# A four-layer graph network: layer end and node tables in one quad-by-quad stage

**Profiler page.** One profiled execution on the slowest core, in us unless ns is written; L12 is line 12 of the kernel. 1 busy time (PEld: TensorE's weight loads), 2 busy tenths in 40 slices (PEclk: granted clock), 3 DMA queues, 4 the chain that ended last, 5 costly groups with the idle time before them and its releaser, 6 DMA issues. The chain is left out here.

```text
span 3851.7 us, 65740 instructions
## 1 busy us (share of the span) xinstructions
PE 3116.7 (81%) x17457; PEld 2169.2 (56%) x17457; DVE 2009.2 (52%) x6187; ACT 1125.3 (29%) x3699; POOL 1692.4 (44%) x1688
## 2 busy tenths in 40 slices
PE   5577777777768799999999999936777773999997
PEld 3466666666644355555555555525555562988886
DVE  5789999999720000000000000037999975777776
ACT  2333333333210000000000000027888853333332
POOL 4447777777577000000000000026777741777773
PEclk7666666666689899999999999967888876999998
DMA  9964444344147675557557655624333312455553
GB/s 304 357 198 116 115 119 120 114 116 120 44 175 253 231 288 203 197 213 274 188 200 257 233 189 196 250 57 91 76 76 77 76 40 91 135 137 139 139 137 92
DMA packets 280249, 619.27 MB, mean 161 GB/s; under 512 B 111677, under 2 KB 197235, under 8 KB 251808
## 3 DMA queue, kind: packets, MB, share of 16 engines
q1 hardware_dynamic: 196848, 449.57, 34.1%
q0 software_dynamic: 80480, 166.61, 16.3%
q10 hardware_dynamic: 2848, 2.29, 0.2%
HBM read 557.59 MB, written 60.70 MB: 161 GB/s over the span
## 5 line engine op out<-in xcount | busy, mean ns | idle before, releaser
L1421 PE MATMUL prop_p_h<-prop_ring,all_acc 128*128 128x448 f32 (+1 forms) x2520 | 954.0, 539 | 10.9 <-DMA prop_ring<-scratch_A 10.9
L1421 PEld LDWEIGHTS prop_p_h<-prop_ring,all_acc 128*128 128x128 f32 x2520 | 476.8, 190 | 469.2 <-issue 457.6
L1470 DVE SCALAR_TENSOR_TENSOR all_acc<-prop_p_h,all_acc 128x448 f32<-128x448 f32 (+1 forms) x70 | 43.5, 622 | 1168.6 <-PE prop_p_h L1421 1163.5
L379 POOL MEMSET all_acc<- 128x13312 f32 (+1 forms) x2 | 16.8, 8418 | 1288.5 <-POOLq L66 1288.5
L1634 PE MATMUL tp_p_sum<-tp_pick,tp_msg 128*128 128x128 f32 x4160 | 491.8, 278 | 68.6 <-DVE tp_msg L1589 68.6
L1634 PEld LDWEIGHTS tp_p_sum<-tp_pick,tp_msg 128*128 128x128 f32 x4160 | 474.4, 193 | 86.4 <-issue 74.0
L738 POOL DMA_INDIRECT attn_gat<-scratch_kv_rows,all_index x416 | 411.8, 990 | 251.0 <-issue 165.5
L1538 POOL DMA_INDIRECT tp_gat<-scratch_tp_rows,all_index x416 | 417.7, 1004 | 165.4 <-issue 102.3
L738 POOL DMA_INDIRECT gat_gat<-scratch_xw_rows,all_index x416 | 406.7, 978 | 183.0 <-issue 127.4
L598 POOL DMA_INDIRECT scratch_A<-matrix_add,matrix_to x416 | 407.3, 979 | 155.4 <-issue 121.5
L1500 ACT COPY all_acc<-prop_p_t 128x512 f32<-128x512 f32 (+1 forms) x70 | 37.8, 539 | 1359.6 <-PE prop_p_t L1397 1359.6
(11 more groups left out here) (257 smaller groups left out, 4908.1 us busy)
## 6 DMA issues: line engine op xcount, KB each, us to landing
prop_ring<-scratch_A SPq DMA_DIRECT2D x180, 1600.0 KB, 8.1
scratch_A<-fill_zeros SPq DMA_DIRECT2D x25, 1600.0 KB
attn_win<-scratch_q_rows SPq DMA_DIRECT2D x416, 64.0 KB
attn_key_row<-scratch_key SPq DMA_DIRECT2D x104, 256.0 KB, 4.0
prop_kept<-scratch_A SPq DMA_DIRECT2D x8, 1600.0 KB, 16.9
attn_gat<-scratch_kv_rows,all_index POOLq DMA_INDIRECT x416
scratch_A<-matrix_add,matrix_to POOLq DMA_INDIRECT x416
gat_gat<-scratch_xw_rows,all_index POOLq DMA_INDIRECT x416
```

Of the source, the lines that this page charges most:

```text
L1421: last = nc.tensor.matmul(p_chunk[n], h[:, k, :], rows[:, a:z], start=k == 0, stop=ends)
L1470: nc.vector.scalar_tensor_tensor(ht[:, a:z], p_chunk[n], 1.0 - ALPHA, x01[:, a:z], ALU.mult, ALU.add).then_inc(evacuated, 1)
```

**Starting point.**

| what | value |
|---|---|
| time, median of 3 (lowest to highest) | 3856.54 us (3852.99 to 3859.72) |
| the profiled execution's own time, its span | 3853.44 us, 3851.7 us |
| busy shares of the span | PE 81%, DVE 52%, POOL 44%, ACT 29% |
| first finish: from the first to the last scatter beside it | 1045.4 to 1096.2 us |
| second finish and graph-attention tables: last sum to the next stage's first VectorE work | 2499.4 to 2582.5 us |
| third finish and tensor-product tables, likewise | 3152.3 to 3260.3 us |
| last finish: first flip on the chain that ended last, to the span's end | 3816.9 to 3851.7 us |

**Task.**

```python
edge_index = jnp.stack([src, dst])
x = _layernorm(x + _L0_gnn_ref(x, src, dst, ...), axis=-1)              # softmax attention, 8 heads
x = _layernorm(x + _L1_gnn_ref(x, edge_index, edge_weight), axis=-1)    # 10 steps of propagation
x = _layernorm(x + _L2_gnn_ref(x, edge_index, edge_weight, ...), axis=-1)
x = _layernorm(x + _L3_gnn_ref(x, edge_index, edge_attr_9, ...), axis=-1)

# _L2_gnn_ref (graph attention): tables of xw and of its two scores; an inner normalisation at its end
xw = (x @ W).reshape(N, H, C)
a_src = jnp.sum(xw * att_src, axis=-1)
a_dst = jnp.sum(xw * att_dst, axis=-1)
...
out = jax.ops.segment_sum(msg, dst, num_segments=N).reshape(N, HC) + bias
return gamma * (out - mu) / jnp.sqrt(var + LN_EPS) + beta

# _L3_gnn_ref (tensor product): products of x with w0..w4, gathered by source, summed by destination
```

**Patch.** One function, `settle`, takes the place of `finish_layer`, `node_tables`, `gat_tables` and `tensor_tables` (those are removed whole and stand above). It runs all of a layer's end quad by quad: flip, add, mean and variance by `bn_stats`/`bn_aggr`, root (ScalarE), reciprocal and shift (VectorE), scaling into x (ScalarE), and for layers 1 and 2, in the same loop, the transposes, the products and the stores of the next tables. Weights are loaded and accumulators cleared within it, row buffers in PSUM go from four to two and their evictions are shared by VectorE (even tiles) and ScalarE (odd tiles). The last layer's output is stored quad by quad. All loops are unrolled. The tables in memory have 25 tiles in place of 28 (one more, blank, for `dst_rows`).

```diff
+class Table:
+    def __init__(self, s, width, loads, stores, clear, ready, hidden=None):
+        self.w_row = s.sb("w_row", [P, width])
+        self.width, self.loads, self.stores, self.clear, self.ready, self.hidden = (
+            width, loads, stores, clear, ready, hidden)
+def gat_table(nc, d, s):
+    H, HD = 4, 32
+    w = s.sb("w", [P, D])
+    table = Table(s, D + 2 * R, [(w[:], d.W2)], [(d.xw_rows, 0, D + R), (d.dst_rows, D + R, D + 2 * R)], None, None, w)
+    heads = table.w_row
+    for n, att in enumerate((d.att_src, d.att_dst)):
+        for h in range(H):
+            col = D + n * R + h
+            table.loads.append((heads[h * HD:(h + 1) * HD, col:col + 1], att[h, :].rearrange("(p o) -> p o", o=1)))
+    def clear(c):
+        return [nc.gpsimd.tensor_copy(heads[:, 0:D], c.ident[:]), nc.gpsimd.memset(heads[:, D:], 0.0)]
+    table.clear, table.ready = clear, lambda chain: None
+    return table
+def tensor_table(nc, d, s):
...
+    v2 = s.sb("v2", [P, 3, U])
+    table = Table(s, TPW, [], [(d.tp_rows, 0, TPW)], None, None)
+    w = table.w_row
+    sU, sV = w[:, D:D + U], w[:, D + U:].rearrange("p (n i w) -> p n i w", n=2, i=3)
+    table.loads += [(w[0:U, 0:U], d.w[0]), (w[0:U, D:D + U], d.w[1])]
+    for i in range(3):
+        comp = slice(U + i, P, 3)
+        table.loads += [(v2[comp, i, :], d.w[2]), (sV[comp, 0, i, :], d.w[3]), (sV[comp, 1, i, :], d.w[4])]
+    def clear(c):
+        return [nc.gpsimd.memset(w[:], 0.0), nc.gpsimd.memset(v2[:], 0.0)]
+    def ready(chain):
+        chain(nc.vector.tensor_scalar(w[:, 0:U], w[:, 0:U], scale[0], None, ALU.mult),
+              nc.vector.tensor_scalar(w[:, U:D].rearrange("p (w i) -> p i w", i=3), v2[:], scale[2], None, ALU.mult),
+              nc.vector.tensor_scalar(sU, sU, scale[1], None, ALU.mult),
+              *[nc.vector.tensor_scalar(sV[:, n], sV[:, n], scale[3 + n], None, ALU.mult) for n in range(2)])
+    table.clear, table.ready = clear, ready
+    return table
+def settle(nc, d, c, name, copies, divide=None, inner=None, make_table=None, out=None, scatters=(), clean=(),
+           clean_late=()):
+    with Stage(nc, name) as s:
+        Q, two = 4, range(2)
+        quads = [(k, min(k + Q, TN)) for k in range(0, TN, Q)]
+        QUADS = len(quads)
+        LAST = 1 if inner else 0
+        y = [s.sb(f"y{k}", [P, Q, D]) for k in range(3)]
+        stats = s.sb("stats", [P, TN, 6])
+        moments = s.sb("moments", [P, TN, 2])
+        std, scale, shift = (s.sb(n, [P, TN]) for n in ("std", "scale", "shift"))
+        eps = s.sb("eps", [P, 1])
+        p_y = [s.ps(f"p_y{b}", [P, Q, P]) for b in two]
+        table = make_table(nc, d, s) if make_table else None
+        if divide:
+            epsilon, heads, pattern = divide
+            den = s.sb("den", [P, Q, heads])
+            p_den = [s.ps(f"p_den{b}", [P, Q, R]) for b in two]
+        if inner:
+            bias_gamma_beta = s.sb("rows3", [P, 3, D])
+            x_beta = s.sb("x_beta", [P, TN, D])
+            params, shifted = s.sem("params"), s.sem("shifted")
+        if table:
+            xt = [s.sb(f"xt{b}", [P, Q, P]) for b in two]
+            rows = [s.sb(f"rows{b}", [P, Q, table.width]) for b in two]
+            blank = s.sb("blank", [P, R])
+            p_xt = [s.ps(f"p_xt{b}", [P, Q, P]) for b in (two if inner else range(1))]
+            p_rows = [s.ps(f"p_rows{b}", [P, table.width]) for b in two]
...
+            if table.hidden is not None:
+                ht = [s.sb(f"ht{b}", [P, Q, P]) for b in two]
+                p_ht = s.ps("p_ht", [P, Q, P])
+                hid, ht_ready = s.sem("hid"), s.sem("ht_ready")
...
+        evens = [sum((min(z, TN) - a + 1) // 2 for a, z in quads[:q]) for q in range(QUADS + 1)]
+        odds = [sum((min(z, TN) - a) // 2 for a, z in quads[:q]) for q in range(QUADS + 1)]
+        block = s.block()
+        @block.sync
+        def _(sp):
+            if inner:
+                for k in range(3):
+                    sp.dma_start(bias_gamma_beta[:, k, :], bc(inner[k], 0, P)).then_inc(params, 16)
+            if table:
+                sp.wait_ge(cleared, 3)
+                for tile, source in table.loads:
+                    sp.dma_start(tile, source).then_inc(loaded, 16)
+                edge = [(t, z - a) for t, a, z in table.stores if z - a == R]
+                for target, size in edge:
+                    sp.dma_start(target[NC:NC + P, :], blank[:, 0:size]).then_inc(blanked, 16)
+                for q, (a, z) in enumerate(quads):
+                    sp.wait_ge(rows_even, evens[q + 1])
+                    sp.wait_ge(rows_odd, odds[q + 1])
+                    for target, b, e in table.stores:
+                        sp.dma_start(target[a * P:z * P, :].rearrange("(t p) f -> p t f", p=P),
+                                     rows[q % 2][:, 0:z - a, b:e]).then_inc(stored[q % 2], 16)
+                for b in two:
+                    sp.wait_ge(stored[b], 16 * len(table.stores) * ((QUADS + 1 - b) // 2))
+                if edge:
+                    sp.wait_ge(blanked, 16 * len(edge))
+            if out is not None:
+                for q, (a, z) in enumerate(quads):
+                    sp.wait_ge(applied, q + 1)
+                    if z < TN:
+                        sp.dma_start(out[a * P:z * P, :].rearrange("(t p) f -> p t f", p=P),
+                                     c.x[:, a:z, :]).then_inc(out_stored, 16)
+                    else:
+                        sp.dma_start(out[a * P:N, :], c.x[0:N - a * P, a, :]).then_inc(out_stored, 16)
+                sp.wait_ge(out_stored, 16 * QUADS)
+        @block.gpsimd
+        def _(pool):
+            if table:
+                first, second = table.clear(c)
+                first.then_inc(cleared, 1)
+                second.then_inc(cleared, 1)
+                nc.gpsimd.memset(blank[:], 0.0).then_inc(cleared, 1)
+                pool.wait_ge(cleared, 3)
+            for g in scatters:
+                for half in two:
+                    scatter_half(pool, d, c, g, half)
+            if inner:
+                pool.wait_ge(params, 48)
+                for a, z in quads:
+                    nc.gpsimd.tensor_tensor(x_beta[:, a:z, :], c.x[:, a:z, :], bc(bias_gamma_beta[:, 2, :], 1, z - a),
+                                            ALU.add).then_inc(shifted, 1)
+            for area in clean:
+                nc.gpsimd.memset(area, 0.0).then_inc(cleaned, 1)
+            if clean_late:
+                pool.wait_ge(flipped, QUADS)
+            for area in clean_late:
+                nc.gpsimd.memset(area, 0.0).then_inc(cleaned, 1)
+            if clean or clean_late:
+                pool.wait_ge(cleaned, len(clean) + len(clean_late))
+        @block.tensor
+        def _(pe):
+            def flip(q):
+                if not 0 <= q < QUADS:
+                    return
+                a, z = quads[q]
+                if q >= 2:
+                    pe.wait_ge(taken, q - 1)
+                if divide:
+                    for t in range(a, z):
+                        nc.tensor.matmul(p_den[q % 2][:, t - a, 0:heads], c.den[:, t * P:(t + 1) * P],
+                                         c.fold[:, 0:heads], start=True, stop=True)
+                for t in range(a, z):
+                    for k in range(copies):
+                        last = nc.tensor.matmul(p_y[q % 2][:, t - a, :], c.acc[:, k, t * P:(t + 1) * P], c.ident[:],
+                                                start=k == 0, stop=k == copies - 1)
+                last.then_inc(flipped, 1)
+            def transpose(q):
+                if not (table and 0 <= q < QUADS):
+                    return
+                a, z = quads[q]
+                pe.wait_ge(applied, q + 1)
+                if q >= len(p_xt):
+                    pe.wait_ge(xt_ready, q + 1 - len(p_xt))
+                for t in range(a, z):
+                    last = nc.tensor.transpose(p_xt[q % len(p_xt)][:, t - a, :], c.x[:, t, :], c.ident[:])
+                last.then_inc(transposed, 1)
+            def multiply(q):
+                if not (table and 0 <= q < QUADS):
+                    return
+                a, z = quads[q]
+                if q == 0:
+                    pe.wait_ge(weights, 1)
+                pe.wait_ge(xt_ready, q + 1)
+                if table.hidden is not None:
+                    if q:
+                        pe.wait_ge(ht_ready, q)
+                    nc.tensor.matmul(p_ht[:, 0:z - a, :], table.hidden[:], xt[q % 2][:, 0:z - a, :], start=True,
+                                     stop=True).then_inc(hid, 1)
+                    pe.wait_ge(ht_ready, q + 1)
+                for t in range(z - a):
+                    before = (rows_even if t % 2 == 0 else rows_odd, (evens if t % 2 == 0 else odds)[q] + t // 2)
+                    if before[1]:
+                        pe.wait_ge(*before)
+                    nc.tensor.matmul(p_rows[t % 2][:], (ht if table.hidden is not None else xt)[q % 2][:, t, :],
```

(174 more changed lines are left out.)

122 lines of the change are left out of this document (removed).

**Predicted.** At the four layer ends no engine is full and work waits in line, phase after phase. Savings of 15 us (second finish), 15 (third) and 4 (last), 34 together, give 3822 us, between 3808 and 3843.

**After the run.** The kernel now needs 0.9% less time.

The changed kernel takes 3819.95 us (median of 4 runs, 3816.99 to 3825.64), beside 3854.76 us of the kernel before (median of 4, 3851.94 to 3859.72): a ratio of 0.991, 95% interval 0.9897 to 0.9922, so 35 us or 0.9% faster.

What follows compares the result with a forecast made beforehand.

Steps and rivals of the forecast that it cites:

- The main cause: Second finish: VectorE's 11.1 us copy behind GpSimd's 11.2 us clear, the weights' wait and a barrier leave the path.
- After layer 1: Second finish with its tables: 83 us become 68, stalls included, so 15 us saved.
- the drain: End of the merged loop: 10 us for short last quad, stores and barrier after layer 1; 12 after layer 2.
- the stall: Second finish: clears beside the loop stall VectorE, as GpSimd's work had before, adding 2 us.
- After layer 2: Third finish: 108 us become 93, from 9 of start, 69 of quads, 12 of drain, 3 of stalls; 15 saved.
- some 11 us a quad: Third finish: two normalisations and half the evictions load VectorE with some 11 us a quad, 69 us of quads.
- The last finish: End of the last layer, 35 us before: quads of about 3.6 us and a small last store save 4 us.
- The way to the other side: Handovers make quads 12 us (second finish) and 16 (third), clears stall VectorE 10: near 3870 us; slower given 0.06.
- The first finish: End of the first layer: held by 40 GpSimd scatters, 51 us, which the change leaves alone; nothing counted.

**Why the prediction was right, and by which errors.**

The prediction was 3822 us, 34 us below before; 3819.95 us were measured, 35 below. Direction and main mechanism were right. That the sum is so near is partly luck: two terms that were too small stand beside one that was too large.

- **The main cause** was named: the setup, that is, the loads of the weights and the clears, leaves the path. Before, VectorE's copy of the identity stood 11.1 us behind GpSimd's clear, and then the weights were loaded, with TensorE and ScalarE idle for 18 us after layer 1; now both run beside the flips (TensorE's turning of the sums) and the first quads. With weights and clears put back ahead of the loop of the changed kernel, the two stretches after layers 1 and 2 grew by 27.7 us, nearly all of the 28.3 us by which the change had shortened them: by 15.1 of 20.9 after layer 1, and by 12.6, more than the 7.4 gained, after layer 2. The merging of finish and tables into one loop, which the change is named after, gave little: with the loop split into a normalising and a table loop, setup still hidden, the stretch after layer 1 took 62.0 us instead of 62.1, that after layer 2 104.5 instead of 100.6.
- **The new arithmetic is part of that cause.** In the kernel before, with setup and clears moved into its finish, a `tensor_scalar` of 4 numbers a partition stood for 9.46 us beside the clear, and that kernel gained 12.6 us in the two stretches, not 27. The prediction did not count this.
- **After layer 1**, 15 us were forecast and 20.9 came. The forecast was 8 us of start, six quads at 8, 10 for the short last quad, the stores and the barrier (the drain) and 2 of stalls; the trace shows 7.6 to the end of ScalarE's first scaling, 48.2 from there to the end of its last, six quads later (8.0 each), 6.4 to drain, and no stall. The failed steps are the drain and the stall: the prediction said that clears had held VectorE before and would cost 2 us again. What had been held was a copy; the new loop's additions and `bn_stats` ran at their usual 0.69 and 0.87 us beside the clear. That a quad averaged just the 8 us forecast is luck: it took 7.25 us where TensorE's granted clock (the share of full speed that it was allowed) was 1.00, and 9.7 us where it was 0.50 or 0.56, and the prediction had no term for the clock.
- **After layer 2**, 15 us were forecast and 7.4 came. The term that failed is the quad: "some 11 us a quad", as if VectorE's own work set it. VectorE's work was less than that, 43.9 of 84.5 us in the loop and 7.2 us in each of the three middle quads, which took 14.0 to 14.9 us: it was the waits that were left out. Six quads took 74.8 us from the first take to the last (12.5 each), the drain 16 instead of 12. One wait is the round trip: a quad goes from VectorE to ScalarE and back twice, and with the loop split a middle quad of the two normalisations took 9.5 us alone, VectorE waiting 2.8 of it for ScalarE. So normalising quad by quad took 73.4 us there, where the kernel before took 62.9 phase by phase, and this loss of 10.5 us eats most of the 11.3 us of setup that left this stretch; with 2.6 us less for tables and close and 3.9 for the interleaving, 7.3 us are left, the gain that came. The other wait is TensorE's: it stopped mid-quad for evictions, 13.8 us in all, so that its next flips came late, and VectorE waited 2.0 to 2.9 us a middle quad for them. With the evictions moved ahead of the next quad's sums these waits went and the middle quads took 11.4 to 12.5 us, but another quad grew by 2.6, and the stretch fell only from 100.6 to 95.9. The granted clock was higher in two of these three quads there (1.00, 0.87 and 0.72 against 0.54, 0.76 and 0.76), so order and clock are not fully separated.
- **The last finish**: 4 us were forecast, 9.7 came. A quad took 2.8 us, not 3.6, and the small last store was under-rated: with the output stored whole again the last finish took 30.8 us instead of 25.0, so the store alone is 5.8.
- **The way to the other side** (12 and 16 us a quad after layers 1 and 2, and 10 us of stalls) did not come: a quad took 8.0 and 12.5 us on average and no clear stalled VectorE. Only the middle quads after layer 2 went some way to 16.
- **The first finish** was counted at nothing, and its scatters took 50.8 us before and after.

The stretch after layer 1 came out at 62.1 us in the changed kernel and at 60.2 in two kernels with the same loop there, one with the output stored whole and one with the evictions moved in the other stage. The granted clock goes with the difference. From one quad's scaling to the next:

| step | changed kernel: us, granted clock | output stored whole: us, granted clock |
|---|---|---|
| 1 | 9.7, 0.56 | 9.7, 0.58 |
| 2 | 7.2, 0.88 | 7.3, 0.86 |
| 3 | 7.25, 1.00 | 7.25, 1.00 |
| 4 | 7.25, 1.00 | 7.25, 1.00 |
| 5 | 8.3, 0.74 | 7.25, 1.00 |
| 6 | 9.7, 0.50 | 8.6, 0.72 |

At 0.50 TensorE runs at 1.2 GHz, at 1.00 at 2.4; the eight product matmuls of a quad took 1.96 us in step 2 and 3.18 in step 6. The steps differ by 2.0 us in all, the whole difference. Why the clock fell a step earlier in the changed kernel stays open; TensorE was busy 4.5 of 7.25 us in steps 3 and 4 of both. Nor was it tried alone what the smaller parts of the change do (25 tiles in place of 28, two row buffers in place of four, loops unrolled); with the loop split, tables and close took 0.3 us less than before after layer 1 and 2.6 less after layer 2, and that is their net effect on the tables at most.

**What to carry to other kernels.**

When two stages are merged, write down separately what waits are taken off the path (loads, clears, barriers, the last store) and what the interleaving itself should give: here the first was nearly all, and after layer 2 the new loop by itself lost time. A clear or a load moved beside other work is free only if that work is of a kind that it does not hold. In a loop that goes round several engines, a quad can cost the round trip, not the busiest engine's share (here 9.5 us, with VectorE busy 6.1); look in the issue order of every engine for an operation that frees a buffer but stands behind the next item's work. An output that is stored in pieces costs little more than its last piece at the end (here 3.3 us after the last scaling, where the whole store took 9.2).

**What the runs showed of the hardware.**

In these traces a clear on GpSimd holds a VectorE `tensor_scalar` or copy with both operands in SBUF for as long as it lasts, however small that operation is (4 numbers a partition: 9.46 us, where later ones of its kind took 0.17), and all that stands behind it in VectorE's order. A `tensor_scalar` that reads PSUM was not held (0.13 us beside a clear), and `bn_stats`, `bn_aggr`, `reciprocal` and `tensor_tensor` were not lengthened beside one (0.87 us for four `bn_stats`, 0.69 for a `tensor_tensor`). In the traces the stall is put into the busy time of the held operation and of those queued behind it, so that a busy VectorE there is a waiting one.
